# Graph, mixture-of-experts and dense-routing kernel on one core: reordered steps at the end of the expert gate, and column sums split between GpSimd and TensorE

**Trace summary.** How to read it: one execution, slowest core, us unless ns; L and a number is a source line. 1 busy time by engine, 2 the same in 40 slices (tenths; PEclk the granted TensorE clock), 3 DMA queues, 4 the chain that set the end, 5 groups by cost and what they waited for, 6 DMA issues and landing times. The chain is left out here.

```text
span 2593.8 us, 48106 instructions
## 1 busy us (share of the span) xinstructions
PE 1691.9 (65%) x11904; PEld 1239.2 (48%) x11905; DVE 1946.4 (75%) x6221; ACT 1111.3 (43%) x2995; POOL 1624.3 (63%) x1644
## 2 busy tenths in 40 slices
PE   0468877756667666565999748656665565431898
PEld 0124445544445444351999625345444454321677
DVE  8989997489888888885344368588888888887424
ACT  0555553145555555445333235344444444433332
POOL 3777777677777777516777774277777777732000
PEclk9989897878998989758999869765767767665899
DMA  8000000063333333215344431233333334718001
GB/s 247 2 6 14 16 14 21 22 230 104 106 105 105 106 106 105 79 47 208 91 106 104 116 109 33 55 106 105 105 104 105 104 105 112 148 50 222 10 12 39
DMA packets 167764, 232.29 MB, mean 90 GB/s; under 512 B 70536, under 2 KB 125524, under 8 KB 167539
## 3 DMA queue, kind: packets, MB, share of 16 engines
q0 software_dynamic: 67760, 139.18, 19.8%
q1 hardware_dynamic: 99904, 91.96, 12.7%
HBM read 191.06 MB, written 39.96 MB: 89 GB/s over the span
## 5 line engine op out<-in xcount | busy, mean ns | idle before, releaser
L2476 POOL DMA_INDIRECT e_rows<-mid_table,rec x488 | 483.8, 991 | 209.3 <-issue 137.4
L1076 POOL DMA_INDIRECT e_rows<-mid_table,e_rec x440 | 428.2, 973 | 143.9 <-issue 126.8
L260 POOL DMA_INDIRECT mid_sorted<-p_record,p_row x342 | 363.2, 1062 | 145.2 <-issue 106.5
L260 POOL DMA_INDIRECT mid_sorted<-keep_record,keep_row x231 | 225.8, 978 | 87.9 <-issue 69.3
L1282 PE MATMUL e_ps_A<-e_rows,e_hot 128*125 128x260 f32 x880 | 272.3, 437 | 2.8 <-DVE e_rows L1118 2.8
L1267 PE MATMUL e_ps_T<-e_identb,e_hot 128*125 128x128 bf16 x440 | 79.0, 266 | 187.3 <-DVE e_hot L1099 187.1
L1772 DVE TENSOR_SCALAR x_hT<-x_ps_h,keep_b1T 128x128 f32<-128x128 f32 x256 | 72.1, 344 | 162.3 <-PE x_ps_y L1811 137.3
L2821 PE MATMUL e_ps_mT<-keep_ident,room 128*128 128x128 f32 x488 | 109.9, 400 | 113.8 <-DVE room L2500 113.8
L1282 PEld LDWEIGHTS e_ps_A<-e_rows,e_hot 128*125 128x125 f32 x880 | 166.4, 211 | 22.6 <-DVE e_rows L1118 4.0
L1231 ACT ACTIVATE e_score<-e_score 128x8 f32<-128x8 f32 x220 | 45.9, 208 | 262.5 <-DVE e_score L1112 262.5
L2743 ACT ACTIVATE room<-room 128x66 f32 x488 | 125.4, 257 | 68.9 <-ACT room L2743 53.4
(11 more groups left out here) (644 smaller groups left out, 4694.7 us busy)
## 6 DMA issues: line engine op xcount, KB each, us to landing
mid_expert_in<-p_zrow SPq DMA_DIRECT2D x1, 8192.0 KB
w<-in_L_ffn_w SPq DMA_DIRECT2D x16, 512.0 KB
x_w<-in_L_ffn_w SPq DMA_DIRECT2D x16, 512.0 KB
x_y<-in_L_ffn_b SPq DMA_DIRECT2D x64, 128.0 KB
x_xs<-mid_expert_in SPq DMA_DIRECT2D x64, 128.0 KB
mid_expert_out<-x_y SPq DMA_DIRECT2D x64, 128.0 KB, 1.7
f_w_all<-in_L_ffn_W SPq DMA_DIRECT2D x16, 512.0 KB
e_rows<-mid_table,rec POOLq DMA_INDIRECT x488
```

Source lines behind the costliest of these rows:

```text
L260: pool.indirect_dma_start(out=to, out_offset=bass.IndirectOffsetOnAxis(ap=row[:, t:t + 1].bitcast(U32), axis=0), in_=record[:, t, :], in_o ...
L1076: pool.indirect_dma_start(out=rows[:, s % RING * 2 + j, :], out_offset=None, in_=k["table"], in_offset=bass.IndirectOffsetOnAxis(ap=rec[:, ...
L2476: pool.indirect_dma_start(out=rows[:, j, q, :], out_offset=None, in_=k["table1"], in_offset=bass.IndirectOffsetOnAxis(ap=rec[:, i * TG + q ...
```

**Timings so far.**

| what | value |
|---|---|
| time, median of three runs | 2591.86 us (2590.13 to 2593.72) |
| profiled execution: its own time | 2595.52 us |
| profiled execution: span | 2593.8 us |
| busy share of the span: PE, DVE, ACT, POOL | 65%, 75%, 43%, 63% |
| gate: DVE `g_back` of group 4 (L1443) | starts at 1123.31 us |
| gate: first DVE step behind the last `choose` (L1491) | starts at 1143.15 us |
| gate: one `choose` of one group (first, L1458 to L1466) | 1124.23 to 1127.29 us |
| DVE step on 125x80 elements, on 125x800 elements (L1460, L1494) | 0.24 us, 0.99 us |
| last stage: ACT `f_rows` of group 4 (L3061) | starts at 2394.14 us, 2.57 us long |
| last stage: DVE copy of the first expert's weights (L3210) | starts at 2409.77 us |
| last stage: first large product on PE (L3306) | starts at 2410.51 us |
| granted TensorE clock, 1100 to 1125 us and 1125 to 1150 us | 0.50, 0.50 |
| granted TensorE clock, 2384 to 2410 us; 2420 to 2450 us | 0.50; 1.00 |

**Reference program.**

```python
# layer 0: one choice for each node; xn = _layernorm(x)
gate_logits = xn @ gate_w + gate_b                 # (3125, 256) @ (256, 16)
topk_vals, topk_idx = jax.lax.top_k(gate_logits, 2)
topk_w = jax.nn.softmax(topk_vals, axis=-1)

# layer 1: one choice for all nodes; x here is _layernorm(x)
logits = jnp.mean(x, axis=1) @ Wr + br             # mean over the 3125 rows, then (256) @ (256, 8)
routing_weights = jax.nn.softmax(logits, axis=-1)
scale = jnp.where(expected_loads > capacity, capacity / expected_loads, 1.0)
routing_weights = jax.nn.softmax(routing_weights * scale, axis=-1)
top_w, top_i = jax.lax.top_k(rw_tok, 2)
top_w = jax.nn.softmax(top_w, axis=-1)
h = gelu(xf @ W1[e] + b1[e]);  y = h @ W2[e] + b2[e]   # for the two experts e chosen
out = _layer_norm(sum of the two y by weight + x, gamma, beta)
```

**Modification.** In the gate, ScalarE copies out group 3 behind the normalisation of group 4, instead of ahead of it. TensorE multiplies the logits of group 3 before it turns group 4, instead of behind that. VectorE keeps the logits of group 1 ahead of the statistics of group 4, instead of behind `choose(0)`, and it chooses the experts of groups 0 to 3 in one pass over 20 tiles and those of group 4 in a second one.

In the last stage GpSimd adds only the first 20 tiles. TensorE adds the column sums of the last five tiles from the rows themselves, two matmuls for each tile, into the same PSUM columns as the two with `added`. ScalarE copies out the last turned group behind its second exponential, instead of behind the copies of weights and biases.

```diff
@@ gate, ScalarE
+            def keep(u):
+                act.wait_ge(s_xT, u + 1)
+                keep_transposed(nc.scalar, s_xTk, xT[:, u % 2], ps_T)
+
             for u in range(NB):
                 normalise(u)
+                if u == NB - 1:
+                    keep(u - 1)
                 if u + 1 < NB:
                     root(u + 1)
-                act.wait_ge(s_xT, u + 1)
-                keep_transposed(nc.scalar, s_xTk, xT[:, u % 2], ps_T)
+                if u != NB - 2:
+                    keep(u)
@@ gate, VectorE
-            iota = spread(k["iota"][0:NP, 0:E0].unsqueeze(1), NP, TB, E0)
-
-            def choose(u):
-                g = group(u)
+            def choose(g):
+                n = g.stop - g.start
+                iota = spread(k["iota"][0:NP, 0:E0].unsqueeze(1), NP, n, E0)
                 for r in range(TOPK):
                     o.done(v.tensor_reduce(best[:, r, g], logit[:, g], AX, ALU.max))
                     o.settle()
-                    o.done(v.tensor_tensor(pick[:, g], logit[:, g], spread(best[:, r, g].unsqueeze(2), NP, TB, E0), ALU.is_equal))
+                    o.done(v.tensor_tensor(pick[:, g], logit[:, g], spread(best[:, r, g].unsqueeze(2), NP, n, E0), ALU.is_equal))
...
                 scales(u - 1)
                 if u == NB - 1:
                     keep_logits(0)
+                    keep_logits(1)
                 measure(u)
             scales(NB - 1)
             o.done(v.memset(ones[:], 1.0))
-            choose(0)
-            for u in range(1, NB):
+            for u in range(2, NB - 1):
                 keep_logits(u)
-                choose(u)
+            choose(slice(0, (NB - 1) * TB))
+            keep_logits(NB - 1)
+            choose(group(NB - 1))
@@ gate, TensorE
             turn(0)
-            for u in range(1, NB):
+            for u in range(1, NB - 1):
                 turn(u)
                 logits(u - 1)
+            logits(NB - 2)
+            turn(NB - 1)
             logits(NB - 1)
@@ last stage, GpSimd
-            for u in range(NB):
+            for u in range(NB - 1):
                 pool.wait_ge(s_xn, u + 1)
@@ last stage, ScalarE
                 act.wait_ge(s_d, n + 1)
                 nc.scalar.activation(row, row, ACT.Exp).then_inc(s_e, 1)
+                if n == 1:
+                    keep_rows(NB - 1)
...
                 nc.scalar.activation(b1[:, r, :], b1_all[:, bass.ds(e[r], 1), :].rearrange("p a c -> p (a c)"), ACT.Copy).then_inc(s_b1c, 1)
-            keep_rows(NB - 1)
@@ last stage, TensorE
-            pe.wait_ge(s_add, TN - 1)
+            pe.wait_ge(s_xn, NB)
+            for t in columns(NB - 1):
+                for c in range(DC):
+                    mm(ps_total[:, c:c + 1], rows[:, t, c * P:(c + 1) * P], one[0:NP, 0:1], start=t == (NB - 1) * TB, stop=False,
+                       skip_group_check=True)
+            pe.wait_ge(s_add, TN - TB - 1)
             for c in range(DC):
-                last = mm(ps_total[:, c:c + 1], added[:, c * P:(c + 1) * P], one[0:NP, 0:1], start=True, stop=True)
+                last = mm(ps_total[:, c:c + 1], added[:, c * P:(c + 1) * P], one[0:NP, 0:1], start=False, stop=c == DC - 1, skip_group_check=True)
             last.then_inc(s_sum, 1)
...
             last.then_inc(s_log, 1)
-            pe.wait_ge(s_xn, NB)
             turn(NB - 1)
```

More of the change, by code:

```diff
@@ L1468, in choose @@
                     if r + 1 < TOPK:
-                        o.done(v.tensor_tensor(pick[:, g], iota, spread(which[:, r, g].unsqueeze(2), NP, TB, E0), ALU.is_equal))
+                        o.done(v.tensor_tensor(pick[:, g], iota, spread(which[:, r, g].unsqueeze(2), NP, n, E0), ALU.is_equal))
                         o.settle()
```

**Forecast.** Short dependent steps at half clock were taken to bound the kernel in both edited stages, each ending in a barrier. 2591.9 us plus 3.6 (gate) and 0.2 (last stage) gave 2595.7, 8 in 10 between 2592.2 and 2599.0.

**After the run.** Slower: a run takes 0.59% more time than it did.

| what | value |
|---|---|
| before, median of eight runs | 2593.21 us (2590.13 to 2596.16) |
| changed, median of eight runs | 2608.65 us (2605.33 to 2610.52) |
| ratio, with its 95% interval | 1.0059 (1.0048 to 1.0070): slower by 0.6% |
| profiled execution of the changed kernel | 2607.07 us, span 2605.3 us |

A forecast was written before the change was run, and what follows sets the result against it.

The forecast's parts named there:

- +3.6 us for the gate: Gate: VectorE's statistics wait about 3.4 us for group 1's logits, ScalarE's copy is exposed; last logits 1143.1 for 1139.5.
- +0.2 us for the last stage: Last stage: 24 matmul records take about 5.2 us where additions and sums took 5.0.
- the shorter choosing: Gate: choosing four groups in one pass costs about 5.6 us for 12.2, done before the last logits; saving off the path.
- The earlier copy of the last group on ScalarE: Last stage: frees ScalarE, but TensorE's first products ran without a wait for it: 0.
- The rival with a faster clock: Last stage: denser matmuls lift TensorE's clock, 3 us less, about 2590 in all; faster by over 0.2% given 0.06.

**Why the prediction was wrong.**

The prediction said that the kernel would get 3.8 us slower, and it got 15.4 us slower. Its sum of +3.6 us for the gate and +0.2 us for the last stage held for these two places, which measured +3.4 and +0.3. The step that failed was unspoken: the sum put the rest of the program at nothing, without a reason, as if code that the change doesn't touch takes as long as before.

**Main cause, left out of the sum: about 11 us in a loop that the change doesn't edit.** Choosing the experts of four groups in one pass makes VectorE's program 39 instructions shorter ahead of the second edge stage. There VectorE runs a loop of 289 instructions, with ten jumps back. Each jump took 0.29 to 0.32 us before the change and 2.79 to 3.37 us in the changed kernel, with five more packets of 8 KB on the instruction queue per turn, and the loop took 465.9 us for 454.8. With 39 increments of an unused semaphore ahead of the loop in the changed kernel, which put it back in its old place, the kernel took 2596.94 us, the jumps 0.29 to 0.34 us and the loop 453.9 us. With 89 of them in the kernel before, whose gate and last stage were unchanged, it took 2604.76 us for 2592.57, and the jumps 2.80 to 3.33 us. So the place of the loop in the program is both needed and enough. With 3.4 us in the gate, 0.3 in the last stage and 11.1 in the loop, 14.8 of the 15.4 us are accounted for; the rest is within the spread of the runs.

In all ten jumps of the changed kernel a packet of 8 KB started on the instruction queue 0.99 to 1.25 us behind the compare-and-branch and took 0.36 to 0.88 us, and VectorE's next instruction came 1.1 to 1.5 us after its end. The ten of the kernel before with 89 increments look the same (1.00 to 1.39 us, 0.32 to 0.86 us, 1.1 to 1.5 us). That the jump waits for this packet is a reading of that order.

The packets also show a spacing. In the changed kernel those of a turn started with VectorE near the 22nd, the 147th and the 280th of the loop's instructions, besides two around the jump; in the kernel before, where the loop lies 39 places later, they started near the 114th and the 238th, 124 apart, in the first turn alone. Read as ends of blocks of 128, an estimate from these distances of 124 to 135, the loop before lay in three blocks (about 109, 128 and 52 instructions) and the changed one in four (about 20, 128, 128 and 13). In three, no later turn brought a packet that the changed kernel has not as well; in four, there were five more a turn. Why the fourth block brings five packets a turn is not shown, and only three places were run. Two shorter loops of VectorE behind the gate, of 23 and of 73 instructions, moved by the same 39 places, and their jumps took what they had taken, 0.02 to 0.04 us and 0.19 us.

**Why 3 us per jump cost 1 us per turn.** VectorE is busy for 35 of the loop's 41.4 us a turn; GpSimd's gathers set the pace. In the loop, before and changed (busy us, mean ns of one | idle before):

```profile
L2476 POOL DMA_INDIRECT e_rows<-mid_table,rec x353 | 348.4, 987 | 107.6 <-issue 97.5 <-PE e_ps_mT L2821 9.4 <-PE e_ps_hT L2815 0.6
```

```profile
L2485 POOL DMA_INDIRECT e_rows<-mid_table,rec x352 | 358.4, 1018 | 107.3 <-issue 98.4 <-PE e_ps_mT L2830 5.8 <-PE e_ps_hT L2824 1.5
```

The gathers fill the whole stretch in both, busy time plus 0.305 us between two. The median gather took 953 ns in both; what exceeds it adds up to 12.3 us before and 23.4 us after, and that difference, 11.1 us, is the loop's loss. Nearly all of the difference lies in one gather of a step, the one that starts while VectorE is at `room`, the first long instruction of the step, before and changed:

```profile
1853.88 1.23 DVE L2500 TENSOR_TENSOR room<-e_hot,e_rows 128x1024 f32<-128x1024 bf16 x1 [0.99 <-DMA e_rows<-mid_table,rec]
1854.73 1.20 POOL L2476 DMA_INDIRECT e_rows<-mid_table,rec  x1 [0.31 <-issue]
```

```profile
1857.05 1.23 DVE L2509 TENSOR_TENSOR room<-e_hot,e_rows 128x1024 f32<-128x1024 bf16 x1 [2.67 <-issue]
1857.18 1.93 POOL L2485 DMA_INDIRECT e_rows<-mid_table,rec  x1 [0.30 <-issue]
```

Such a gather ended 2.04 to 2.06 us after the start of `room` in all 44 cases before and in 41 changed, early or late as it had begun; two that began within 0.02 us of `room` lasted the usual 953 ns. Before, it began 0.60 to 1.04 us behind that start; in the changed kernel the stall put `room` later against the row of gathers, it began 0.09 to 1.02 us behind, and 23 gathers lasted over 1.3 us, for one before. These gathers exceed the median by 9.4 us in sum before and by 20.4 us after. What holds them through VectorE's steps is not shown. The rest of its stall VectorE mostly made up from its own slack: its waits for gathered rows fell from 36.6 to 15.1 us.

**The gate: right in mechanism and size.** Forecast was +3.6 us: VectorE stalls about 3.4 us on the logits of the second group ahead of the last group's statistics, the last group's copy is no longer hidden behind logits, and the shorter choosing lies off the path. The stall was 3.2 us (the statistics began 3.4 us later against the stage's start), TensorE stood idle 1.36 us for the copy, and the gate took 54.95 us for 51.53, or +3.4. With VectorE keeping the second group's logits behind the last group's statistics, so that the stall is gone, the last logits came 1.7 us earlier and were still 1.7 us later than before; that other half is left with the new order of transposes and logits. VectorE waited 1.97 us for the last logits with four groups already chosen: the pass over twenty tiles took 5.6 us, as forecast, for the 12.2 us of four single ones, and none of the saving counted.

**The last stage: right.** Forecast was +0.2 us for twenty matmul records against five additions. With the change's edits of the last stage alone, in the kernel before, the trace showed +0.3 us and the kernel took 2594.27 us, 1.0002 of before (0.9993 to 1.0012). The earlier copy of the last group on ScalarE gained nothing, as TensorE's first products took 4.54 us before and after.

**The rival with a faster clock: it did not come.** Denser matmuls were to lift TensorE's clock ahead of the first products. The granted clock stayed at 0.50 from 2403 to 2427 us of the changed kernel, with the twenty-four records in it, and the first products took the same 4.54 us.

**The range** of 2592.2 to 2599.0 us held the time of the changed kernel with VectorE's loop put back in its old place (2596.94), not that of the change as it stands (2608.65). It had no room for a cause outside the edited stages.

**What to carry to other kernels.**

A change in the number of instructions ahead of a long hardware loop can be a change to that loop, on that engine; here it was for a loop of 289 instructions (2.8 to 3.4 us a jump back for 0.3) and not for loops of 23 and 73. When a profile has a loop of a few hundred instructions on one engine, look at the time from its compare-and-branch to the next instruction and at the packets of the instruction queue, before and after; a wait "issue" that recurred once a turn was its mark here, and 39 idle instructions where the engine waits anyway undid it. A saving on an engine that then waits for another one (here the shorter choosing, behind the logits) is none; ask first what it will wait for.

**What the runs showed that was not expected.**

- A jump back of VectorE's sequencer took 0.29 us in one place of the program and 2.8 to 3.4 us in another, for the same 289 instructions, with 5 packets of 8 KB a turn.
- The stall did not add up in full: 28.7 us of it in ten jumps lengthened the loop by 11.1 us, and did so through GpSimd: one gather in eight lasted until 2.05 us after the start of a VectorE instruction, up to 1.96 us for 1.45 before.
- The kernel with 39 instructions more was 11.7 us faster than that without them.
